# Attention with a ternary feed-forward part: 24 instead of 32 gate tiles for the first token group alone, with stores, load places and transform order moved

## The chip, the cores and the metric

The kernel runs on all 8 cores of one Trainium2 chip, 1024 of the 8192 tokens on each. The time is device microseconds of the slowest core, and the figure compared is the median over runs.

## The reference, cut to what matters

Layer norm, gated linear attention and its output projection come first; the change does not touch what they compute. What it moves is the feed-forward part:

```python
def fwht(x): ...                       # normalised Walsh-Hadamard transform along the last axis
def act_quant(x):                      # per token, 8 bit
    scale = 127.0 / jnp.clip(jnp.max(jnp.abs(x), axis=-1, keepdims=True), EPS)
    return jnp.clip(jnp.round(x * scale), -128.0, 127.0) / scale
def weight_quant(w):                   # ternary, one scale for the whole matrix
    scale = jnp.clip(jnp.mean(jnp.abs(w)), EPS)
    return jnp.clip(jnp.round(w / scale), -1.0, 1.0) * scale
def h_bitlinear(x, w):
    return jnp.einsum('bsh,oh->bso', act_quant(fwht(x)), weight_quant(w))
...
x = x + _layernorm(_L0_attn_ref(_layernorm(x), ...))
h = _layernorm(x)
gate, up = h_bitlinear(h, w_gate), h_bitlinear(h, w_up)      # 2048 -> 8192
x = x + _layernorm(h_bitlinear(silu(gate) * up, w_down))     # 8192 -> 2048
```

Weights come as f32, so each core reads every tile of w_gate, w_up and w_down from HBM (1 MB per tile of 128 x 2048, 64 tiles per matrix), sums |w| of the whole matrix before the first use of it, and makes ternary tiles.

## The kernel before

The 1024 tokens of a core are two groups of 512. After the attention part (to about 685 us) come the output projection (the "wo" steps -32 to -1), the gate/up steps 0 to 191 and 112 down steps. One weight tile times one group of tokens is a unit: 16 matmuls of 128x512 (L978 for gate and up, L986 for down).

STEPS_GU is the order of the gate/up steps, set by NS = 32: steps 0 to 31 take gate tiles 0 to 31 for group 0 alone, while group 1 is still in its attention output and its transform; steps 32 to 63 gate tiles 32 to 63 for both groups; steps 64 to 127 up tiles 32 to 63 (both) and 0 to 31 (group 0 alone) in turn; steps 128 to 191 gate and up tiles 0 to 31 for group 1 alone. The ternary tiles that are needed a second time are stored to HBM by POOL (tern_gu, L1932) and read back by ACT's DMA queue (L1766).

A load goes from HBM to one of eight load places (wfb0 to wfb7; SP's queue, L1958). Either it is a tile: ACT scales it to int8 in place (scale, L1749), DVE clamps it to -1, 0, 1 into one of six ring entries tq0 to tq5 (clamp, L1323), and PE takes it from there. Or it is a sum: ACT takes |w| and its sum (weight_abs, L1552), and the tile is dropped. A function entry_table plans at build time which job has which place at which step: in steps 0 to 9 places 0 to 2, in steps 10 to 125 places 0 to 6 (3 to 6 lie in the buffer of x1, the attention's residual sum, which is saved to HBM first). Sixteen down tiles (d0, d3, ... d45) are made ahead, in steps 164 to 186: they take a ring entry, are stored to HBM (tern_d) and read back when the down steps need them. Each engine runs its steps' instructions in the written order; a late one holds all behind it on that engine. ACT runs in a step first its scales and sums in the planner's order, then its part of the transforms and the copies (beside_first), then the sigmoids of the gate (L1843).

Before a matrix product the tokens of a group go through a transform (class Transform, four of them, XF): T0 and T1 for the inputs of the two groups (4 quads of 4 x 128 rows), T2 (called T8 in the code, at step T8 = 129) and T3 (T9 = 194) for the down inputs (16 quads). Each is: hadamard matmuls per quad on PE (L927, with ACT evacuating, L1789), pairs of add and subtract on DVE (L1349, L1352), absolute values on ACT (L1796), maxima and a fold on DVE (L1360, L1366, L1368), a transpose on PE (L938) and columns of scales, a broadcast over the partitions, and per quad a quantise on DVE (L1426) and a widening copy on ACT (L1801). The layer norm ahead of T0 and T1 gives xhat on DVE (L1339), which PE transposes (L911) and ACT evacuates (L1781). The steps at which each part runs come out of a small planner in Transform, from how much spare time (vfree, afree) it is told there is.

x1 (4 MB per core) is stored by POOL in one DMA (L1927) once all eight chunks of 128 rows are there.

## Time and profile before

| | us |
|---|---|
| median of 3 runs (2475.63 to 2477.81) | 2476.88 |
| the profiled execution | 2474.06 |
| its span on the slowest cores (0 and 4) | 2472.5 |
| TensorE busy in it | 2197.2 |
| VectorE busy | 1197.0 |
| ScalarE busy | 1275.0 |

All rows below are of core 4. In a table of windows each row has a stretch in us, its length, the busy time of PE, PEld, DVE, ACT and POOL with the number of instructions in brackets, then PE's granted clock as a share of full speed, the mean busy share of the DMA engines and GB/s. In a timeline a row has the start, the time it took (of all the instructions it puts together), engine, line, operation, output and inputs, count, and in square brackets how long the engine idled before it and what released it. The steps' starts were found by counting the matmuls: step 0 at 837.7, step 24 at 996.5, step 32 at 1034.5, step 64 at 1283.7, step 128 at 1615.2, step 145 at 1754.3, the first down step at 1951.3.

### The profile page before, as it was taken

How to read it: one execution, taken by the hardware profiler on the slowest of the kernel's cores; microseconds unless marked ns; L12 is line 12 of the kernel's file. 1: busy time of each engine (PE TensorE's matmuls, PEld its weight loads, DVE VectorE, ACT ScalarE, POOL GpSimd, SP SyncE). 2: the span in 40 equal slices, each digit the busy share in tenths (PEclk: the TensorE clock that was granted, in tenths of full speed). 3: DMA queues.
4: the chain of work that ended last, by engine and by line, in shares of the span. 5: the costliest groups of instructions: out<-in, count | busy, mean ns of one | idle time of the engine just before them, and what ended most of it. 6: DMA issues, size and time to landing. Idle time of an engine off the chain costs nothing.

```text
span 2472.5 us, 31018 instructions; the slowest of 8 cores (2458.3 to 2472.5 us)
## 1 busy us (share of the span) xinstructions
PE 2197.2 (89%) x10648; PEld 1019.2 (41%) x10648; DVE 1197.0 (48%) x1676; ACT 1275.0 (52%) x1344; POOL 80.3 (3%) x148
## 2 busy tenths in 40 slices
PE   2865999999889686788999999988988899999998
PEld 1432444555444232333444444433433344444443
DVE  4543133455555746433544444425667657770125
ACT  3623465443443656687775555454556655760141
POOL 0000000000000001000000000000000000000000
PEclk9987999999899798999999999999999999999999
DMA  7754779879960358899999999854676645742346
GB/s 213 259 184 169 209 181 263 222 199 218 224 170 2 131 198 296 253 338 337 340 341 314 312 313 314 279 215 145 210 241 216 223 141 167 261 151 77 111 153 205
DMA packets 96124, 543.67 MB, mean 220 GB/s; under 512 B 11296, under 2 KB 11936, under 8 KB 41698
## 3 DMA queue, kind: packets, MB, share of 16 engines
q1 hardware_dynamic: 62354, 440.57, 52.4%
q0 software_dynamic: 15184, 67.55, 11.7%
q10 hardware_dynamic: 18432, 33.56, 4.3%
q8 instruction: 89, 1.46, 0.2%
q14 instruction: 65, 0.53, 0.1%
HBM read 533.68 MB, written 41.94 MB: 233 GB/s over the span
## 4 chain that ended last, share of the span: by engine, by line
PE 68%; DMA 10%; DVE 8%; issue 7%; ACT 6%; ACTq 0%; DVEq 0%; POOL 0%; SPq 0%; POOLq 0%
PE ps L978 26%; PE ps L986 16%; PE ps L927 5%; DMA wfb<-wut 4%; PE ps L759 4%; PE ps L780 4%; PE ps L864 3%; ACT wfb L1749 3%; PE ps L727 2%; PE ps L658 1%; PE ps L702 1%; DMA xin<-x_own 1%; PE ps L739 1%; DMA wq_s<-wq 1%; DVE P L1506 1%
## 5 line engine op out<-in xcount | busy, mean ns | idle before, releaser
L978 PE MATMUL ps<-xq,tq 128*128 128x512 bf16 x4096 | 917.1, 386 | 64.1 <-DVE P L1506 25.1
L978 PEld LDWEIGHTS ps<-xq,tq 128*128 128x128 fp8e4 x4096 | 403.9, 99 | 573.0 <-issue 113.8
L1749 ACT ACTIVATE wfb<-wfb,is_col 128x2048 int8<-128x2048 f32 x192 | 381.9, 1996 | 180.7 <-DMA wfb<-wut 92.1
L1552 ACT ACTIVATE wfb<-wfb 128x2048 f32<-128x2048 f32 x175 | 333.8, 1908 | 149.6 <-DMA wfb<-wut 62.8
L986 PE MATMUL ps<-tq,P 128*128 128x512 fp8e4 x1664 | 367.6, 381 | 7.2 <-ACT P L1760 4.1
L1323 DVE TENSOR_SCALAR tq<-wfb 128x2048 fp8e4<-128x2048 int8 x192 | 234.8, 1223 | 278.2 <-ACT wfb L1749 180.3
L986 PEld LDWEIGHTS ps<-tq,P 128*128 128x128 bf16 x1664 | 163.4, 98 | 206.8 <-issue 13.6
L1513 DVE SCALAR_TENSOR_TENSOR P<-ps,s,P 128x512 f16<-128x512 f32 x128 | 96.1, 751 | 251.4 <-PE ps L978 251.0
L1843 ACT ACTIVATE sig_scr<-P 128x512 f16<-128x512 f16 x128 | 77.8, 624 | 203.3 <-DVE P L1506 203.2
L927 PE MATMUL ps<-P,hi_t 128*128 128x512 f16 x640 | 149.5, 383 | 27.7 <-ACT P L1789 23.1
L1506 DVE TENSOR_TENSOR P<-ps,bc_g 128x512 f16<-128x512 f32 x128 | 87.8, 686 | 68.9 <-PE ps L978 68.9
L780 PE MATMUL ps<-xT,wg_s 128*128 128x512 bf16 x512 | 121.0, 391 | 0.0
L1789 ACT ACTIVATE P<-ps 128x512 f16<-128x512 f32 x144 | 82.9, 595 | 71.1 <-PE ps L927 71.1
L864 PE MATMUL ps<-wo_s,P_T 128*128 128x512 bf16 x512 | 115.3, 385 | 3.2 <-DVE P_T L1167 2.1
L759 PE MATMUL ps<-wv_s,xT 128*128 128x512 bf16 x512 | 114.9, 379 | 0.9 <-DVE kq L1139 0.9
L927 PEld LDWEIGHTS ps<-P,hi_t 128*128 128x128 f16 x640 | 61.7, 98 | 107.7 <-issue 36.5
L986 PE MATMUL ps<-tq,xq 128*128 128x512 fp8e4 x384 | 85.3, 379 | 0.0
L1760 ACT ACTIVATE P<-ps,deq 128x512 f16<-128x512 f32 x24 | 16.2, 686 | 122.6 <-PE ps L986 122.6
L1490 DVE TENSOR_TENSOR P<-P,sig_scr 128x512 f16<-128x512 f16 x128 | 53.5, 418 | 52.4 <-ACT sig_scr L1843 52.4
L864 PEld LDWEIGHTS ps<-wo_s,P_T 128*128 128x128 bf16 x512 | 50.4, 99 | 65.0 <-issue 8.4
L1426 DVE TENSOR_TENSOR P<-P 128x2048 int8<-128x2048 f16 x34 | 76.6, 2285 | 0.4
L780 PEld LDWEIGHTS ps<-xT,wg_s 128*128 128x128 bf16 x512 | 50.7, 101 | 58.2 <-issue 6.8
(198 smaller groups left out, 1914.0 us busy)
## 6 DMA issues: line engine op xcount, KB each, us to landing
wfb<-wgt SPq DMA_DIRECT2D x128, 1024.0 KB, 9.0
wfb<-wut SPq DMA_DIRECT2D x128, 1024.0 KB, 10.6
wfb<-wdt SPq DMA_DIRECT2D x128, 1024.0 KB, 7.2
tern_gu<-tq POOLq DMA_DIRECT2D x64, 256.0 KB, 7.7
tq<-tern_gu ACTq DMA_DIRECT2D x64, 256.0 KB, 4.8
tq<-tern_d ACTq DMA_DIRECT2D x64, 256.0 KB, 2.7
tern_d<-tq POOLq DMA_DIRECT2D x48, 256.0 KB, 6.7
xin<-x_pre SPq DMA_DIRECT2D x8, 1024.0 KB, 10.4
```

Source lines behind the costliest of these rows:

```text
L759: mm = t.matmul(out=ps[r % 3][:, 0:512], lhsT=xT[:, j, c * 128:(c + 1) * 128], rhs=wv_s[d][:, j, :], start=(j == 0), stop=(j == 15))
L780: mm = t.matmul(out=ps[r % 3][:, 0:512], lhsT=wg_s[h % 2][:, j, oc * 128:(oc + 1) * 128], rhs=xT[:, j, half * 512:(half + 1) * 512], start ...
L864: mm = t.matmul(out=ps[u % 4][:, 0:512], lhsT=P_T[G][:, pj(G, j), ci * 128:(ci + 1) * 128], rhs=wo_s[cb][:, j, :], start=(j == 0), stop=(j ...
L927: mm = t.matmul(out=ps[4 + u % 3][:, 0:512], lhsT=hpm_t[:, neg * 128:(neg + 1) * 128], rhs=src[:, j * 512:(j + 1) * 512], start=(j == 0), ...
L978: mm = t.matmul(out=ps[k % 4][:, 0:512], lhsT=tq[e.slot][:, j, :], rhs=xq[g][:, j, :], start=(j == 0), stop=(j == 15))
L986: mm = t.matmul(out=ps[bank][:, 0:512], lhsT=XQ_DST[2 + g][k4][:, kk * 512 + tok * 128: kk * 512 + tok * 128 + 128], rhs=w[:, kk * 512:(kk ...
L1323: v.tensor_scalar(out=tq[e.slot][:].rearrange("p j c -> p (j c)"), in0=wfb[e.job.slot][:].bitcast(I8T)[:, 0:D], scalar1=1.0, scalar2=-1.0, ...
L1506: tok = own(v.tensor_tensor(out=P, in0=ps[k % 4][:, 0:512], in1=bc_g[g][:], op=OP.mult), s_gue)
L1513: own(v.scalar_tensor_tensor(out=P, in0=ps[k % 4][:, 0:512], scalar=s127[:, 1:2], in1=P, op0=OP.mult, op1=OP.mult), s_gue)
L1552: s.activation(out=w, in_=w, func=AF.Abs, accum_out=scol[:, j.col:j.col + 1]).then_inc(s_wab, 1)
L1749: s.activation(out=w.bitcast(I8T)[:, 0:D], in_=w, func=AF.Copy, scale=is_col[:, m:m + 1]).then_inc(s_wsc, 1)
L1789: s.activation(out=SLOTS[x.n][x.out[q]][:, jo * 512:(jo + 1) * 512], in_=ps[4 + u % 3][:, 0:512], func=AF.Copy).then_inc(s_hbe, 1)
```

## The change

NS is 24 instead of 32. So steps 0 to 23 take gate tiles for group 0 alone, steps 24 to 63 gate tiles for both groups, steps 64 to 127 have 40 up tiles for both and 24 for group 0 alone, and group 1 alone has steps 128 to 175. The down steps begin at step 176. The ring entries stored for reading again fall from 64 to 48 gate and up tiles.

x1 is stored in eight DMAs, each behind its chunk. Load places 0 to 5 are open from step 5 to step 125 (place 6 isn't used any more), and what waited for the one store waits for all eight. Four more |w| sums run in the attention part, in the wo steps up to -13.

The sixteen down tiles made ahead no longer take a ring entry: clamp_early writes them into the second half of their own load place, POOL stores them from there, and the next load into the place waits for that store (s_es). They are planned at steps 150 to 172. ACT runs scales first, then beside_first, then the sums.

The transforms are planned with a lag: a pair runs at the earliest a step after its hadamard's evacuation, and columns two steps after the fold instead of one. T0's fold moves from step -5 to -7 and its columns from -4 to -5. T1's statistics run at -12, -6, -4, 0 (before -12, -8, -4, 0), xhat at 0, 0, 1, 2 (1, 1, 2, 2), transposes at 1, 2, 3, 4 (2, 2, 3, 3), hadamards at 5 to 8 (4 to 7), fold at 16 (15), columns at 18 (16), quantise at 19 to 22 (17 to 20). T2's fold is at 172 (176), columns at 174 (177), quantise two per step at 175 to 182 (one per step at 178 to 193).

```diff
-NS = 32
+NS = 24
...
-SUMS_ATT = "av" * 5 + "vav" * 6 + "a" * (6 + 8 + 40 + 6)
+SUMS_ATT = "av" * 5 + "vav" * 6 + "a" * (6 + 8 + 40 + 10)
...
-    for a, b in zip(alone, both):
-        steps += [("u", b, (0, 1)), ("u", a, (0,))]
+    for i, b in enumerate(both):
+        steps.append(("u", b, (0, 1)))
+        steps += [("u", a, (0,)) for a in alone if a * len(both) // NS == i]
...
+class Early:
+    def __init__(self, what):
+        self.what, self.job, self.stored, self.nstore = what, None, True, 0
...
+    def add_early(what, slots):
+        first[what] = Early(what)
+        add_job(what, None, "t", slots)
+        jobs[-1].early, first[what].job = first[what], jobs[-1]
...
-        slots = (0, 1, 2) if s < 10 or s >= FIRST_C + 24 else (0, 1, 2, 5, 6)
-        if 10 <= s < FIRST_C - 2:
-            slots = (0, 1, 2, 3, 4, 5, 6)
+        slots = (0, 1, 2, 3, 4, 5) if 5 <= s < FIRST_C - 2 else (0, 1, 2)
+        if FIRST_C - 2 <= s < FIRST_C + 24:
+            slots = (0, 1, 2, 4, 5) if s < FIRST_C + 8 else (0, 1, 2, 5)
...
-                add(("d", 3 * nd), None, slots)
-                ents[-1].at = s
+                add_early(("d", 3 * nd), slots)
...
-    def __init__(self, n, nq, rot, t_had, vfree, afree, base, prep=None):
+    def __init__(self, n, nq, rot, t_had, vfree, afree, base, prep=None, lag=1):
...
-            while ip < np_ and vb > 0 and self.had[self.pairs[ip][3]] < t:
+            while ip < np_ and vb > 0 and self.had[self.pairs[ip][3]] + lag <= t:
...
-                if self.t_pair[p] is None or self.t_pair[p] >= t:
+                if self.t_pair[p] is None or self.t_pair[p] + lag > t:
...
-        self.t_col = t + 1
-        self.t_bc = t + 2
-        t = t + 2
+        self.t_col = t + 2
+        self.t_bc = t + 3
+        t = t + 3
...
-               [-20 + 2 * c for c in range(4)])),
-    Transform(1, 4, 4, 4, lambda t: 1.7, lambda t: 1.7, (32, 4, 4, 3, 2, 4),
-              ([-12 + 4 * c for c in range(4)], [1, 1, 2, 2], [2, 2, 3, 3])),
-    Transform(2, 16, 2, T8, lambda t: 5.3 if t < T8 + 16 else 2.4, lambda t: 2.0,
+               [-20 + 2 * c for c in range(4)]), 0),
+    Transform(1, 4, 4, 5, lambda t: 2.0, lambda t: 1.7, (32, 4, 4, 3, 2, 4),
+              ([-12, -6, -4, 0], [0, 0, 1, 2], [1, 2, 3, 4])),
+    Transform(2, 16, 2, T8, lambda t: 5.8 if t < T8 + 16 else 2.7, lambda t: 2.3,
...
     def wait_job(h, j):
-        h.wait_ge({"a": s_wab, "v": s_wav, "t": s_ter}[j.eng], j.count)
+        if j.early:
+            h.wait_ge(s_es[j.slot], 16 * j.early.nstore)
+        else:
+            h.wait_ge({"a": s_wab, "v": s_wav, "t": s_ter}[j.eng], j.count)
+
+    def early_tile(e):
+        return wfb[e.job.slot][:].bitcast(FP8)[:, D:2 * D]
...
+        def clamp_early(e):
+            v.wait_ge(s_wsc, e.job.count)
+            v.tensor_scalar(out=early_tile(e), in0=wfb[e.job.slot][:].bitcast(I8T)[:, 0:D],
+                            scalar1=1.0, scalar2=-1.0, op0=OP.min, op1=OP.max,
+                            saturate=False).then_inc(s_ter, 1)
...
-            if step < WO1 - 4 and step % 2:
+            if step < -12 and step % 2:
                 sum_some(1)
...
             for j in jobs_of_step(step):
-                scale(j) if j.entry else weight_abs(j)
+                if j.eng == "t":
+                    scale(j)
             beside_first(step)
+            for j in jobs_of_step(step):
+                if j.eng == "a":
+                    weight_abs(j)
...
-        p.wait_ge(s_x1, NCH)
-        rows = lambda t: t.rearrange("(c p) f -> p c f", p=128)
-        p.dma_start(out=rows(x1_d), in_=x_res[:]).then_inc(s_x1s, 16)
+        for c in range(NCH):
+            p.wait_ge(s_x1, c + 1)
+            p.dma_start(out=x1_d[c * 128:(c + 1) * 128, :], in_=x_res[:, c, :]).then_inc(s_x1s, 16)
...
+            elif j.early:
+                p.wait_ge(s_ter, j.count)
+                p.dma_start(out=copy_of(j.what), in_=early_tile(j.early)
+                            ).then_inc(s_es[j.slot], 16)
...
-                y.wait_ge(s_x1s, 16)
+                y.wait_ge(s_x1s, 16 * NCH)
```

On ACT, in the steps from 129 on that carry T2's hadamards, before (wfb is a load place, with scol the |w| sum; tq<-tern_gu a copy read back; P and xq<-ps x4 the evacuation of a quad; sig_scr the sigmoid):

```order
701 L1843 ACTIVATE sig_scr_63<-P_1_44 128x512
702 L1766 DMA tq_58<-tern_gu 128x1024
703 L1552 ACTIVATE wfb_50,scol<-wfb_50 128x2048
704 L1789 ACTIVATE xq_46<-ps 128x512 x4
705 L1766 DMA tq_59<-tern_gu 128x1024
706 L1552 ACTIVATE wfb_53,scol<-wfb_53 128x2048
707 L1789 ACTIVATE P_0_43<-ps 128x512 x4
708 L1843 ACTIVATE sig_scr_64<-P_1_44 128x512
```

and after:

```order
719 L1804 DMA tq_57<-tern_gu 128x1024
720 L1827 ACTIVATE xq_46<-ps 128x512 x4
721 L1590 ACTIVATE wfb_50,scol<-wfb_50 128x2048
722 L1885 ACTIVATE sig_scr_63<-P_1_44 128x512
723 L1804 DMA tq_58<-tern_gu 128x1024
724 L1827 ACTIVATE xq_46<-ps 128x512 x4
725 L1590 ACTIVATE wfb_52,scol<-wfb_52 128x2048
726 L1804 DMA tq_59<-tern_gu 128x1024
```

The sum has moved from ahead of the four evacuations to behind them, still ahead of the sigmoid.

On POOL, where the early down tiles begin, before (tq is a ring entry, wfb a load place):

```order
99 L1932 DMA tern_gu<-tq_61 128x2048
100 L1932 DMA tern_gu<-tq_57 128x2048
101 L1932 DMA tern_d<-tq_61 128x2048
102 L1932 DMA tern_d<-tq_57 128x2048
103 L1932 DMA tern_d<-tq_59 128x2048
```

and after:

```order
82 L1974 DMA tern_gu<-tq_59 128x2048
83 L1974 DMA tern_gu<-tq_56 128x2048
84 L1978 DMA tern_d<-wfb_50 128x2048
85 L1978 DMA tern_d<-wfb_48 128x2048
86 L1978 DMA tern_d<-wfb_49 128x2048
87 L1978 DMA tern_d<-wfb_50 128x2048
```

The stores of early tiles now come out of load places 0 to 2 (wfb_48 to wfb_50), and each place comes back after three.

On DVE, where T2's quantise (L1426, after: L1462) meets the first down steps, before (L1323 clamps a tile, L1513 multiplies a unit of up into the gate, L1490 the silu, L1349 the first pair of T3):

```order
1119 L1426 TENSOR_TENSOR P_0_43<-P_0_43 128x2048
1120 L1323 TENSOR_SCALAR tq_61<-wfb_48 128x2048
1121 L1513 SCALAR_TENSOR_TENSOR P_1_44<-ps,s,P_1_44 128x512
1122 L1426 TENSOR_TENSOR P_0_43<-P_0_43 128x2048
1123 L1323 TENSOR_SCALAR tq_56<-wfb_49 128x2048
1124 L1490 TENSOR_TENSOR P_1_44<-P_1_44,sig_scr_65 128x512
1125 L1513 SCALAR_TENSOR_TENSOR P_1_44<-ps,s,P_1_44 128x512
1126 L1426 TENSOR_TENSOR P_0_43<-P_0_43 128x2048 x2
1127 L1323 TENSOR_SCALAR tq_58<-wfb_50 128x2048
1128 L1323 TENSOR_SCALAR tq_59<-wfb_55 128x2048
1129 L1349 TENSOR_TENSOR xq_47<-xq_47 128x2048
```

and after:

```order
1104 L1353 TENSOR_SCALAR tq_59<-wfb_48 128x2048
1105 L1549 SCALAR_TENSOR_TENSOR P_1_44<-ps,s,P_1_44 128x512
1106 L1452 COPY P_0_43<-ps 128x512
1107 L1462 TENSOR_TENSOR P_0_43<-P_0_43 128x2048 x2
1108 L1353 TENSOR_SCALAR tq_60<-wfb_49 128x2048
1109 L1526 TENSOR_TENSOR P_1_44<-P_1_44,sig_scr_65 128x512
1110 L1549 SCALAR_TENSOR_TENSOR P_1_44<-ps,s,P_1_44 128x512
1111 L1462 TENSOR_TENSOR P_0_43<-P_0_43 128x2048
1112 L1462 TENSOR_TENSOR P_0_43<-xq_46,P_0_43 128x2048 x2
1113 L1462 TENSOR_TENSOR P_0_43<-P_0_43 128x2048
1114 L1353 TENSOR_SCALAR tq_56<-wfb_50 128x2048
1115 L1462 TENSOR_TENSOR P_0_43<-xq_46,P_0_43 128x2048
```

Before, the last two of sixteen quads are quantised in the first two down steps (x2 after the last multiply of up); now the last multiply of up (1110) has only two behind it and fourteen ahead of it in the queue.

## Rows read from the trace of the kernel before

**Rows 1.** Table of windows, cut at the steps' starts, and two pieces inside.

```profile
837.70:996.50 158.80, 111.61 (x522) 50.35 (x521) 86.90 (x114) 95.11 (x87) 15.24 (x25) 0.89 0.70 238
996.50:1034.50 38.00, 28.89 (x128) 11.90 (x129) 17.33 (x25) 20.19 (x16) 4.34 (x8) 1.00 0.84 269
1034.50:1283.70 249.20, 229.82 (x1026) 101.22 (x1027) 106.22 (x170) 193.41 (x192) 0.54 (x1) 0.97 0.99 334
1120.00:1160.00 40.00, 31.79 (x130) 13.20 (x129) 13.17 (x21) 29.82 (x33) 0.00 (x0) 0.91 1.00 331
1200.00:1235.00 35.00, 35.00 (x163) 15.84 (x162) 18.08 (x29) 26.84 (x27) 0.00 (x0) 1.00 0.99 336
1283.70:1615.20 331.50, 331.50 (x1537) 150.29 (x1536) 141.94 (x159) 179.93 (x120) 16.81 (x31) 1.00 0.89 309
1615.20:1754.30 139.10, 120.36 (x529) 52.19 (x528) 55.45 (x59) 73.94 (x107) 0.00 (x0) 0.96 0.47 160
1754.30:1951.30 197.00, 173.18 (x762) 75.73 (x761) 145.34 (x162) 121.83 (x93) 8.68 (x16) 0.94 0.68 230
1951.30:2472.50 521.20, 502.75 (x2311) 226.34 (x2309) 247.37 (x227) 219.49 (x196) 17.35 (x32) 0.99 0.49 163
```

**Rows 2.** Timeline of all engines in two of steps 24 to 31.

```profile
1010.71 3.61 PE L978 MATMUL ps<-xq,tq 128*128 128x512 bf16 x16 [1.13 <-DVE tq L1323]
...
1011.20 0.63 ACT L1843 ACTIVATE sig_scr<-P 128x512 f16<-128x512 f16 x1 [2.22 <-DVE P L1506]
1011.74 1.99 ACT L1749 ACTIVATE wfb<-wfb,is_col 128x2048 int8<-128x2048 f32 x1
1013.96 1.23 DVE L1323 TENSOR_SCALAR tq<-wfb 128x2048 fp8e4<-128x2048 int8 x1 [2.58 <-ACT wfb L1749]
1015.11 0.68 DVE L1506 TENSOR_TENSOR P<-ps,bc_g 128x512 f16<-128x512 f32 x1
...
1015.45 3.61 PE L978 MATMUL ps<-xq,tq 128*128 128x512 bf16 x16 [1.13 <-DVE tq L1323]
```

**Rows 3.** Timeline of ACT and PE in the hadamard steps.

```profile
1644.52 1.91 ACT L1552 ACTIVATE wfb<-wfb 128x2048 f32<-128x2048 f32 x1
...
1648.28 0.60 ACT L1789 ACTIVATE P<-ps 128x512 f16<-128x512 f32 x1 [0.29 <-PE ps L927]
...
1664.27 1.67 PE L927 MATMUL ps<-P,hi_t 128*128 128x512 f16 x4 [3.14 <-ACT P L1789]
```

**Rows 4.** Timeline of DVE in steps 153 to 156.

```profile
1784.29 1.23 DVE L1352 TENSOR_TENSOR P<-P 128x2048 f16<-128x2048 f16 x1
1785.69 0.69 DVE L1506 TENSOR_TENSOR P<-ps,bc_g 128x512 f16<-128x512 f32 x1 [0.17 <-PE ps L978]
...
1792.60 0.69 DVE L1506 TENSOR_TENSOR P<-ps,bc_g 128x512 f16<-128x512 f32 x1 [0.17 <-PE ps L978]
```

**Rows 5.** Timeline of PE from step 165 to the first down step.

```profile
1840.37 6.09 PE L978 MATMUL ps<-xq,tq 128*128 128x512 bf16 x16 [5.53 <-DMA tq<-tern_gu]
...
1919.87 15.96 PE L978 MATMUL ps<-xq,tq 128*128 128x512 bf16 x64 [6.28 <-DMA tq<-tern_gu]
...
1956.86 3.73 PE L986 MATMUL ps<-tq,P 128*128 128x512 fp8e4 x11 [2.83 <-DVE P L1513]
```

**Rows 6.** Timeline of PE around the columns of T0 and T1.

```profile
819.26 0.59 PE L938 MATMUL ps<-hi_t,P 128*128 128x128 f16 x4 [9.53 <-DVE P L1368]
...
861.63 1.01 PE L911 MATMUL ps<-hi_t,P 128*128 128x128 f16 x8 [7.08 <-ACT P L1781]
...
957.26 0.58 PE L938 MATMUL ps<-hi_t,P 128*128 128x128 f16 x4 [11.83 <-DVE P L1368]
```

**Rows 7.** Timeline of DVE and ACT: T0's quantise and widening copies.

```profile
829.83 8.90 DVE L1426 TENSOR_TENSOR P<-P 128x2048 int8<-128x2048 f16 x4
...
832.21 1.91 ACT L1801 ACTIVATE xq<-P 128x2048 bf16<-128x2048 int8 x1 [1.38 <-DVE P L1426]
```

**Rows 8.** DMA issues in 840 to 870: KB each, median us to landing.

```profile
x_d<-x_res POOLq DMA_DIRECT2D x1, 4096.0 KB, 23.8
```

**Rows 9.** DMA issues of the page, section 6: KB each, median us to landing.

```profile
wfb<-wdt SPq DMA_DIRECT2D x128, 1024.0 KB, 7.2
...
tern_d<-tq POOLq DMA_DIRECT2D x48, 256.0 KB, 6.7
```

33 lines of the change are left out of this document (23 added, 10 removed).

## The prediction, made before the changed kernel ran

> **What bounds the kernel now.** I read first the table of busy times cut at the starts of the steps [rows 1], found by counting the matmuls in the trace. A column of PE busy below the length of its stretch is what can be won there. Between 1283.7 and 1615.2 PE is busy for the whole 331.5 us, with 96 units (16 matmuls of 128x512), so one unit is 3.45 us, and no other edit than less PE work could shorten that stretch. Everywhere else in the gate/up part PE loses time: by units of 3.45 the stretch of steps 0 to 23 (158.8 us) has 82.8 us of units, steps 24 to 63 (38.0 + 249.2 = 287.2 us) have 8 + 64 units = 248.4 us, steps 128 to 144 (139.1 us) have 17 units and 16 hadamard quads of the same size = 113.9 us, steps 145 to 191 (197.0 us) have 47 units = 162.2 us. That is 38.8, 25.2 and 34.8 us lost in the last three, by idle time and by the lower granted clock that follows it.
>
> Then I asked at each place which wait ends last. In steps 24 to 31, which work for group 0 alone, a step takes 4.74 us (from 1010.71 to 1015.45): it is a ring of work in fixed order, ACT's scale of 2.0 us, DVE's clamp behind it (2.58 us of waiting), PE's unit behind the clamp (1.13 us), and ACT's sigmoid of the gate [rows 2]. PE has 3.45 us of work in it. Steps 34 to 48 are ended by DMA: at 331 GB/s, DMA share 1.00, PE has 31.8 of 40 us; from step 49, with one |w| sum per step less, PE is full at 336 GB/s [rows 1]. Steps 128 to 144: PE waits up to 3.14 us for the ACT evacuations of the hadamard, which stand behind a 1.91 us |w| sum [rows 3]. Steps 145 to 191: DVE has almost no gap, 0.17 us per two steps, while the pairs of the transform run [rows 4], and later PE waits for copies of ternary tiles and DVE [rows 5].
>
> **1. Steps up to 24.** The number of units until step 24 stays. What moves is transforms. T0's fold runs two steps earlier, and PE's wait of 9.53 us for it at 819.26 [rows 6] gets more cover. DVE behind it has its quantise until 838.73 [rows 7], so that not all of it comes forward: I take -4.5 (0 to -9.5). T1's xhat and transposes are spread over steps 0 to 4 instead of 1 to 3. The waits of 7.08 us and the like there [rows 6] come from a chain that stays in order, so 0 (-7 to +6). T1's columns come two steps after the fold instead of one; PE's wait of 11.83 us [rows 6] gets one more step of 4.74 us and a lighter queue in front: -9 (0 to -11.8). Places 3 to 5 open at step 5 once x1 is stored. The store of 4 MB took 23.8 us in one piece [rows 8]; in eight pieces seven are written before the last chunk of x1 is there, so the wait at step 5 is not longer than that at step 10. Sum -13.5 (-6 to -22).
>
> **2. Steps 24 to 63.** Eight gate tiles move from "alone" to "both groups", so all 40 steps have two units: 80 units, 276.0 us. The ring of work, 4.74 us for one unit with one load, takes with one sum more (1.9) and a second evacuation (0.7) some 7.3 us at worst where the loads stand ready, against 6.9 of PE; two units on PE let the next scale start earlier, so I count it as hidden. DMA: I count 81 loads in these steps instead of 86 (four sums go to the attention part). 81 x 1.05 MB over 280 us is 304 GB/s, below the 336 at which PE was full [rows 1]. I add 4 us, a widening (1.91) and its unit being late at the seam, twice. After: 280; before: 287.2 with 27.6 us less work. As the 8 units leave steps 128 on, I write the gain as lost time: 38.8 to 4, -34.8 (-20 to -38).
>
> **3. Steps 64 to 127.** 40 steps of two, 24 of one: 104 units, 359 us, PE full before and after; 99 loads and 23 stores are 306 GB/s, as before 309 [rows 1]. Lost time 0 (0 to +15).
>
> **4. Group 1 alone.** From 64 steps to 48, with 16 units (55.2 us) gone that parts 2 and 3 have taken on. In the hadamard steps the sum now stands behind ACT's four evacuations. ACT has 4 x 0.6 + 1.9 + 0.6 = 4.9 us in a step of 6.9 [rows 3], so it is free when the next quad comes; I leave 5 of the 25.2 us lost, for the steps in which DVE takes three pairs: -20. In steps 145 to 175 the rest of the transform is as large as before (each pair is 2 x 1.23 us, DVE [rows 4]) but has 31 instead of 47 steps. One round of two steps with a pair in each takes DVE 6.74 of 6.91 us (1785.69 to 1792.60), as much as PE's two units, and the early clamps (1.2 each) come on top from step 150. The ends: DVE's 145.3 us of the stretch [rows 1] less 14 quantisings that move behind (31) and the evacuations of 16 units (about 15) is 99, less than PE's 31 units, 107 us, so nothing need be lost; or the same 34.8 us are lost as before, since the chain through ACT, DVE and PE in each step is the same, and a few us more. I take 34, the nearest row being the stretch itself: 141 us. Of what makes up the loss, the waits for copies of 5.53 and 6.28 us [rows 5] should be gone, since the early tiles no longer take ring entries, and the time goes into the early tiles' own cycle: store 6.7, load 7.2 [rows 9], scale 2.0, clamp 1.2, issue 0.5, 17.6 us per place, three places. At 150 to 153 a place is asked for again after three steps (14 us), so ACT waits 3.5 to 4.7 us there once. -3.6 for the seam (2.83 us at 1956.86 [rows 5]). Sum -23.6 (-48 to +1).
>
> **5. Down steps.** T8's quantising is planned at steps 175 to 182, and the first down step is 176: 14 of the 16 quads fall into down steps, each 2.23 us on DVE and 1.91 on ACT [rows 7]. ACT then has 4 x 0.6 + 2 x 1.91 + 2.0 in two steps of three, 7.5 us per step, against 6.9 on PE. From step 178 on the hadamard of T9 asks for ACT too, and waits for it the first time. The trace of before has no place where the two meet. The ends are 0, if the queues even out over the steps, and seven steps of 10 us (+22), if each unit of PE waits for both quads' way through ACT and DVE. I take +9: 0.6 us of ACT in each of seven steps (4), and one wait of 5 for the first hadamard.
>
> The sum is -13.5 - 34.8 + 0 - 23.6 + 9 = -62.9. The profiled execution took 2474.06 us, 0.1% less than the median of the runs shown, so I put the sum at the median: 2476.9 - 62.9 = 2414.
>
> **Rivals.**
> *(a) The early tiles hold up everything; slower.* An early tile now frees its place only when its store has landed; ACT's next scale in that place stands in its order ahead of all later evacuations and sigmoids, and PE's units wait for those. The 16 tiles go through three places, five cycles in a row between steps 150 and 172, for which the steps give some 100 us. With the landing at L, the five cycles take 5 x (10.9 + L): 88 us at 6.7 [rows 9]. Over L = 9.1 each further us costs 5; the whole gain is used up at L = 22, and at 23.8, as the store of x1 took [rows 8], the sum is +11, 2488. Against it: stores of this size landed in 6.7 us in a stretch where DVE was 74% busy [rows 1, 9]. The Trainium skill, page "SBUF — State Buffer", section "Who interferes with whom", gives a mechanism by which L could rise: DVE in its two-port modes locks GpSimd out, and a DMA issued from GpSimd waits for its descriptors meanwhile. By that rule these stores, issued from POOL beside a DVE that is nearly full, are the ones to suffer, and the time is that of this rival; the trace, with its 6.7 us, does not bear it out so far. Chance 0.05.
> *(b) Six places are too few for the loads.* Before, seven places held the loads of steps 10 to 125; now six. If the rate falls by the same share, 336 x 6/7 = 288 GB/s: steps 24 to 63 take 295 us (+15), steps 64 to 127 take 381 (+22): 2451. It decides if a load takes over about six steps' share of time to come round. Against it: PE was full with a rate of 309, not 336, for most of the time, and the places lay idle then. 0.13.
> *(c) T8 too late.* With 16 steps fewer the chain fold, columns, broadcast and quantise meets the first down step, and PE waits for most of a quad's way, each two steps. If each of the first seven down steps takes 10 instead of 6.9 us, that is 21.7 instead of the 9 counted, and half a wait like that of 11.83 us at step 16 [rows 6] comes at the seam: +18.6, 2433. 0.15.
> *(d) The rings are hidden throughout.* Lost time in steps 145 to 175 falls to 10 and part 5 to 0: 2381. 0.07.
> *(e) It doesn't do what it says:* loads are as late in steps 24 to 48 as before because DMA was the limit whatever the units; then part 2 gives -10 only, 2439. 0.08. The forecast itself has the remaining 0.52.
>
> **How the numbers follow.** The forecast's own range, from half the bounds of parts 1, 4 and 5, is 2396 to 2430. (b) and (e) reach 2451, (d) 2381; leaving out (a) and the outer part of (d) gives the range 2384 to 2452. Two measurements of this kernel can be told apart from about 0.2%, 5 us: only (a), or several cases together, comes near 2472: faster 0.92, same 0.02, slower 0.06.
>
> **What would show it.** Right: step 24 starts near 983; steps 24 to 63 take about 280 us with PE over 97% busy, no DMA share of 1.00; the hadamard steps 128 to 144 take about 119; the first down matmul comes near 1880 (1951.3 less 13.5, 34.8 and 23.6); the early stores land in about 7 us; the down part is some 9 us longer than 521. Wrong: a wait of ACT for loads into places 0 to 2 between steps 150 and 172 (a); DMA share at 1.00 or ACT waiting for loads in steps 64 to 127 (b); PE waiting for DVE or ACT by over 20 us in the first seven down steps (c).

## The result, and the profile after

The changed kernel takes 2413.0 us (median of three, 2411.6 to 2415.2) against 2476.9 us (2475.6 to 2477.8); the ratio is 0.9744, with a 95% interval of 0.9721 to 0.9766. The forecast was 2414. The profiled execution took 2413.0 us, its slowest core 2411.4. Runs in which one die held a lower clock are left out of these figures and of all that follow. All rows are of core 4 (span 2409.9 us), unless another is named.

The stretches between the same steps as in [rows 1]: columns are start and end, length, busy time of PE, PEld, DVE, ACT and POOL (instructions), PE's granted clock, DMA share, GB/s. The rows are steps 0 to 23, 24 to 63, 64 to 127, 128 to 144, 145 to 175 and the down part.

```profile
837.30:981.40 144.10, 110.15 (x521) 49.84 (x520) 83.06 (x111) 88.83 (x83) 14.79 (x25) 0.95 0.68 230
981.40:1264.10 282.70, 278.60 (x1284) 125.68 (x1282) 133.88 (x211) 215.73 (x212) 0.54 (x1) 0.99 0.90 314
1264.10:1623.20 359.10, 359.10 (x1665) 162.84 (x1664) 147.96 (x167) 199.87 (x140) 12.44 (x23) 1.00 0.91 313
1623.20:1741.70 118.50, 114.45 (x529) 51.45 (x528) 55.45 (x59) 72.87 (x106) 0.00 (x0) 1.00 0.50 162
1741.70:1883.50 141.80, 116.60 (x506) 50.24 (x505) 109.78 (x131) 78.20 (x55) 9.34 (x18) 0.95 0.67 225
1883.50:2409.90 526.40, 506.95 (x2310) 227.13 (x2310) 268.80 (x234) 237.11 (x206) 16.61 (x31) 0.98 0.49 161
```

PE now has 278.6 of 282.7 us in steps 24 to 63, where DMA share was 0.99 from step 32 on and is 0.90, and 114.5 of 118.5 in the hadamard steps, at a granted clock of 1.00 instead of 0.96. By units of 3.45 us, as in the forecast, steps 24 to 63 lose 6.7 us (before 38.8), the hadamard steps 4.6 (25.2), steps 145 to 175 lose 34.8 (34.8). The down part is 5.2 us longer. The 0.90 is a mean. Within these steps there are stretches in which the DMA engines and PE are full at once:

```profile
1050.00:1100.00 50.00, 50.00 (x234) 22.67 (x232) 25.57 (x40) 39.70 (x41) 0.00 (x0) 1.00 1.00 341
```

The timeline of PE around the transforms of T0 and T1 and the seam at step 24, which answers [rows 6]:

```profile
808.60 0.38 PE L968 MATMUL ps<-hi_t,P 128*128 128x128 f16 x4 [1.92 <-DVE P L1404]
819.31 2.04 PE L977 MATMUL ps<-P,cf_t 128*128 128x512 f32 x2 [6.87 <-DVE P L1411]
...
950.34 0.53 PE L968 MATMUL ps<-hi_t,P 128*128 128x128 f16 x4 [5.29 <-DVE P L1404]
960.69 2.05 PE L977 MATMUL ps<-P,cf_t 128*128 128x512 f32 x2 [4.83 <-DVE P L1411]
...
990.81 9.62 PE L1008 MATMUL ps<-xq,tq 128*128 128x512 bf16 x36 [3.17 <-ACT xq L1839]
```

T0's wait of 9.53 us for the fold has become 1.92 for the fold and 6.87 for the broadcast behind it. T1's 11.83 has become 5.29 and 4.83. In step 24 PE waits 3.17 us for a widening copy of T1.

The timeline of DVE in one round of two steps, of those from 158 to 170 (L1542 evacuates a gate unit, L1396 is a maximum, L1359 the clamp of an early down tile):

```profile
1818.79 0.68 DVE L1542 TENSOR_TENSOR P<-ps,bc_g 128x512 f16<-128x512 f32 x1
...
1822.22 1.23 DVE L1396 TENSOR_TENSOR xq<-xq,P 128x2048 f16<-128x2048 f16 x1 [2.41 <-ACT P L1834]
1824.05 1.23 DVE L1359 TENSOR_SCALAR wfb<-wfb 128x2048 fp8e4<-128x2048 int8 x1 [0.60 <-ACT wfb L1787]
...
1827.06 0.68 DVE L1542 TENSOR_TENSOR P<-ps,bc_g 128x512 f16<-128x512 f32 x1
```

and of ACT in the same round (sigmoid, absolute value, scale):

```profile
1819.62 0.63 ACT L1885 ACTIVATE sig_scr<-P 128x512 f16<-128x512 f16 x1 [2.08 <-DVE P L1542]
...
1820.16 1.89 ACT L1834 ACTIVATE P<-P 128x2048 f16<-128x2048 f16 x1
...
1821.96 1.99 ACT L1787 ACTIVATE wfb<-wfb,is_col 128x2048 int8<-128x2048 f32 x1
```

The round takes 8.27 us (1818.79 to 1827.06), PE needs 6.9 of it. DVE waits for ACT, then ACT for DVE: this is a part of what still loses time in steps 145 to 175. In all, PE is idle there for 19.6 us on this core: 6.7 for DVE behind such rounds, 5.7 for copies, 4.2 for the fold of T2, and the rest in shorter waits.

The first down step and one hadamard step behind it, on PE:

```profile
1883.46 9.84 PE L1016 MATMUL ps<-tq,P 128*128 128x512 fp8e4 x32 [5.47 <-ACT P L1839]
...
1898.41 1.02 PE L957 MATMUL ps<-P,hi_t 128*128 128x512 f16 x4 [2.52 <-ACT xq L1827]
...
1914.84 1.02 PE L957 MATMUL ps<-P,hi_t 128*128 128x512 f16 x4 [0.77 <-ACT P L1827]
```

The widening copies do hold PE at the seam, 5.47 us; then PE waits once for the evacuation of T3's first hadamard, 2.52 us, and after that less than a us in some steps. On other cores the two are the other way round: on cores 1, 3 and 5 2.48 at the seam and 5.3 to 5.5 at the hadamard.

The landing of the down tiles' loads and of the early tiles' stores in 1755 to 1885 (KB each, median us to landing):

```profile
wfb<-wdt SPq DMA_DIRECT2D x18, 1024.0 KB, 6.8
...
tern_d<-wfb POOLq DMA_DIRECT2D x16, 256.0 KB, 4.9
```

### The profile page after: what moved, and what is told of

Read it like the earlier page. It is cut to its first block, busy times and chain, and to the rows that moved or that the text cites. A ratio compares the mean times of both kernels' runs of the same rounds, so it can differ in the third digit from the quotient of the medians.

```text
span 2411.4 us, 30893 instructions; the slowest of 8 cores (2391.5 to 2411.4 us)
## 1 busy us (share of the span) xinstructions
PE 2179.6 (90%) x10648; PEld 1016.2 (42%) x10648; DVE 1196.5 (50%) x1676; ACT 1273.7 (53%) x1344; POOL 74.7 (3%) x139
## 4 chain that ended last, share of the span: by engine, by line
PE 73%; DVE 8%; DMA 7%; issue 5%; ACT 5%; ACTq 0%; DVEq 0%; POOL 0%; SPq 0%; POOLq 0%
PE ps L1008 31%; PE ps L1016 18%; PE ps L957 5%; PE ps L789 4%; PE ps L810 3%; PE ps L894 2%; PE ps L757 2%; DMA xin<-x_own 2%; ACT wfb L1787 2%; PE ps L769 2%; PE ps L732 1%; PE ps L688 1%; DMA wfb<-wut 1%; DMA wq_s<-wq 1%; ACT P L1834 1%
## 5 line engine op out<-in xcount | busy, mean ns | idle before, releaser
L1008 PE MATMUL ps<-xq,tq 128*128 128x512 bf16 x4096 | 903.1, 382 | 24.0 <-DVE tq L1353 8.2
L1353 DVE TENSOR_SCALAR tq<-wfb 128x2048 fp8e4<-128x2048 int8 x176 | 214.9, 1222 | 269.1 <-ACT wfb L1787 174.2
L957 PE MATMUL ps<-P,hi_t 128*128 128x512 f16 x640 | 147.6, 380 | 21.4 <-ACT P L1827 14.5
L1542 DVE TENSOR_TENSOR P<-ps,bc_g 128x512 f16<-128x512 f32 x128 | 87.8, 686 | 69.5 <-PE ps L1008 69.5
L1462 DVE TENSOR_TENSOR P<-P 128x2048 int8<-128x2048 f16 x34 | 76.2, 2282 | 0.4
L789 PEld LDWEIGHTS ps<-wv_s,xT 128*128 128x128 bf16 x512 | 50.0, 98 | 56.0 <-issue 1.4
## 6 DMA issues: line engine op xcount, KB each, us to landing
xin<-x_pre SPq DMA_DIRECT2D x8, 1024.0 KB, 10.3
```

The source lines that it names most:

```text
L789: mm = t.matmul(out=ps[r % 3][:, 0:512], lhsT=xT[:, j, c * 128:(c + 1) * 128], rhs=wv_s[d][:, j, :], start=(j == 0), stop=(j == 15))
L957: mm = t.matmul(out=ps[4 + u % 3][:, 0:512], lhsT=hpm_t[:, neg * 128:(neg + 1) * 128], rhs=src[:, j * 512:(j + 1) * 512], start=(j == 0), ...
L1008: mm = t.matmul(out=ps[k % 4][:, 0:512], lhsT=tq[e.slot][:, j, :], rhs=xq[g][:, j, :], start=(j == 0), stop=(j == 15))
L1353: v.tensor_scalar(out=tq[e.slot][:].rearrange("p j c -> p (j c)"), in0=wfb[e.job.slot][:].bitcast(I8T)[:, 0:D], scalar1=1.0, scalar2=-1.0, ...
L1542: tok = own(v.tensor_tensor(out=P, in0=ps[k % 4][:, 0:512], in1=bc_g[g][:], op=OP.mult), s_gue)
```

## The experiments

The attention part ahead lets step 0 begin anywhere from 822 to 842 us, while the length of a stretch changes less from core to core. In the changed kernel it is 0.3 us in steps 0 to 23, nothing in steps 64 to 144, 0.8 us in steps 24 to 63, 2.8 in the down part, but 7 us in steps 145 to 175 (134.6 to 141.7). In the kernel before, steps 24 to 63 differ by 4.4 us (284.8 to 289.2), and "wo" takes 152.5 us on some cores and 154.4 on others. So the experiments are read by stretches, in us: medians over the six cores whose matmuls are all in the trace. "wo" is from the first matmul of the output projection to step 0, over all eight cores. "sum" is the median of wo and that of the time from step 0 to the end together, so it can differ by up to 1.5 from the sum of a row. In steps 145 to 175 four kernels that differ from the changed one only ahead of step 145 (a_oldt01, a_x1ten, a_sums88, a_stats8) have 134.8 to 136.0 where it has 136.7 itself, so a median there is good to some 2 us.

| kernel | wo | 0-23 | 24-63 | 64-127 | 128-144 | 145 to down | down | sum |
|---|---|---|---|---|---|---|---|---|
| before | 152.6 | 158.7 | 287.3 | 331.5 | 138.9 | 198.6 | 522.0 | 1789.3 |
| after | 155.1 | 144.0 | 282.3 | 359.1 | 118.5 | 136.7 | 528.6 | 1724.2 |
| b_order | 153.4 | 158.7 | 287.5 | 331.5 | 118.2 | 199.1 | 522.1 | 1769.6 |
| b_ns24 | 154.3 | 158.8 | 286.5 | 359.1 | 139.4 | 142.8 | 531.8 | 1773.1 |
| a_oldorder | 155.4 | 143.9 | 282.5 | 359.1 | 140.5 | 137.9 | 527.7 | 1747.1 |
| a_ns32 | 155.2 | 144.0 | 284.1 | 331.5 | 118.2 | 198.9 | 516.7 | 1748.6 |
| a_ring | 155.2 | 144.1 | 282.2 | 359.1 | 118.5 | 143.1 | 529.1 | 1731.2 |
| a_oldt01 | 155.9 | 158.4 | 278.9 | 359.1 | 118.6 | 136.0 | 528.9 | 1736.1 |
| a_x1ten | 155.2 | 144.0 | 282.2 | 359.1 | 118.5 | 134.8 | 528.2 | 1721.8 |
| a_late1 | 155.2 | 143.9 | 282.3 | 359.1 | 118.5 | 147.6 | 527.5 | 1734.7 |
| a_maxlate | 155.1 | 144.9 | 282.2 | 359.1 | 118.5 | 139.6 | 528.6 | 1728.6 |
| a_sums88 | 152.1 | 143.8 | 290.6 | 359.1 | 118.5 | 135.5 | 527.9 | 1728.2 |
| a_stats8 | 152.7 | 146.3 | 282.8 | 359.1 | 118.5 | 135.5 | 528.0 | 1721.7 |
| a_absfirst | 152.7 | 146.2 | 282.1 | 359.1 | 118.5 | 128.1 | 525.7 | 1713.9 |

**ACT's order alone, on the kernel before (b_order).**

```diff
             for j in jobs_of_step(step):
-                scale(j) if j.entry else weight_abs(j)
+                if j.entry:
+                    scale(j)
             beside_first(step)
+            for j in jobs_of_step(step):
+                if not j.entry:
+                    weight_abs(j)
```

> The kernel before, with one part of the change alone: in a step ACT runs its scales, then its part of the transforms, then the |w| sums. Theory: the hadamard steps 128 to 144 lost 25 us because the evacuations of each quad stood behind a sum of 1.9 us; they fall from 139 to about 119 us, and the whole from 2477 to 2457 (2453 to 2462), with nothing else moved by more than 2 us. Rival: these steps are ended by DVE's three pairs in some of the steps; then they fall by less than 8 us and the whole stays above 2469.

The ratio is 0.9899 (0.9873 to 0.9925), with times of 2451.9 and 2455.4. The hadamard steps in the table of windows of this kernel:

```profile
1610.60:1728.90 118.30, 114.53 (x530) 51.41 (x529) 55.44 (x59) 72.94 (x106) 0.00 (x0) 1.00 0.56 190
```

20.8 us less than [rows 1] has, and no other stretch moves by more than 1. The rival falls.

**ACT's old order, on the changed kernel (a_oldorder).** The same lines the other way round.

> The changed kernel with ACT's old order (scales and sums as planned, then the transforms). Theory: the hadamard steps go from 118.5 to about 139 us, the whole from 2414 to 2434 (2429 to 2439), all other stretches within 2 us. Rival (with the pairs planned a step after the evacuation, the order doesn't matter any more): under +8, below 2422.

2429.9 to 2436.5, ratio to before 0.9817 (0.9785 to 0.9849). Groups of instructions on PE in the hadamard steps (busy us, mean ns, then idle time before them and its releaser), of this kernel:

```profile
L957 PE MATMUL ps<-P,hi_t 128*128 128x512 f16 x256 | 60.5, 384 | 19.0 <-ACT P L1827 15.9 <-ACT xq L1827 3.1
```

and of the changed kernel:

```profile
L957 PE MATMUL ps<-P,hi_t 128*128 128x512 f16 x256 | 58.3, 379 | 4.0 <-ACT P L1827 4.0
```

The wait for the evacuations is back, 15 us of it, and with it the lower clock, 0.95: 22 us in all. So the order is worth 20.7 to 22 us, whether T2's pairs are planned one way or the other, and the rival falls.

**32 gate tiles again (a_ns32).**

```diff
-NS = 24
+NS = 32
...
-                wait_job(v, [j for j in JOBS if j.slot == 3 + oc // 8][-1])
+                for j in [j for j in JOBS if j.slot == 3 + oc // 8][-1:]:
+                    wait_job(v, j)
```

> The changed kernel with 32 gate tiles for group 0 alone instead of 24, all else as changed. Theory: steps 24 to 63 lose again what they lost before (38.8 us against 6.7), the last transform is quantised ahead of the first down step again and gives 5 back; with one place fewer than the kernel before had, the DMA-bound steps 34 to 48 may lose a little more: 2442 (2436 to 2455). Rival: DMA limits steps 24 to 63 whatever the units, and the 24 is worth less than 10: below 2424.

2436.8 to 2443.8, ratio 0.9847 (0.9825 to 0.9868). In windows, steps 24 to 63 and the down part:

```profile
988.50:1274.80 286.30, 259.89 (x1156) 113.80 (x1155) 125.56 (x195) 209.61 (x202) 4.88 (x9) 0.97 0.93 314
...
1925.60:2441.00 515.40, 500.90 (x2311) 225.97 (x2309) 238.82 (x221) 211.39 (x191) 16.92 (x32) 0.99 0.48 164
```

By the medians, steps 24 to 63 lose 284.1 - 248.4 = 35.7 us, against 6.3 with 24 tiles; the down part is 11.9 shorter; steps 145 on lose 7 more (36.7 against 29.7). Together the 24 is worth 24.4 us. The rival falls: at the same 314 GB/s PE has 276 us of units in these steps with 24 tiles and 248 with 32.

**24 gate tiles on the kernel before, with only what they need (b_ns24).**

```diff
-NS = 32
+NS = 24
...
-    for a, b in zip(alone, both):
-        steps += [("u", b, (0, 1)), ("u", a, (0,))]
+    for i, b in enumerate(both):
+        steps.append(("u", b, (0, 1)))
+        steps += [("u", a, (0,)) for a in alone if a * len(both) // NS == i]
...
+        slots = (0, 1, 2, 3, 4, 5) if 10 <= s < FIRST_C - 2 else (0, 1, 2)
+        if FIRST_C - 2 <= s < FIRST_C + 24:
+            slots = (0, 1, 2, 4, 5) if s < FIRST_C + 8 else (0, 1, 2, 5)
...
-lambda t: 5.3 if t < T8 + 16 else 2.4, lambda t: 2.0,
+lambda t: 5.8 if t < T8 + 16 else 2.7, lambda t: 2.3,
```

> The kernel before with 24 gate tiles for group 0 alone, and of the rest only what this needs: the new order of the up steps, the numbers of T2's plan (else it isn't ready by the first down step) and no place 6 (it lies where group 1's gate tiles are now written earlier). ACT's order, the ring for early tiles, the single x1 store, places from step 10 and T0 and T1 stay. Theory: steps 24 to 63 come to 284 us with 80 units, the hadamard steps stay at 139, steps 0 to 23 at 158.7, steps 145 to 175 at about 142, down at 528: from step 0 to the end 1637 - 29 (steps 24 to 63) - 7 (145 on) + 7 (down) = 1608, the whole 2447 (2440 to 2456). Rival: without the places from step 5 and the earlier T1, step 24 finds T1 unfinished and waits 10 us or more for it: 2457 and above.

2455.6 to 2458.5, ratio 0.9931 (0.9915 to 0.9946): 17 us, not 30. Neither theory is right. Steps 24 to 63 came to 286.5 where 284 was expected, which still takes 28.4 off their lost time; but steps 145 on gained 1 us in lost time instead of the 7 of the sum (the 142 us expected for them were right, but the 7 does not follow from them), and the down part lost 9.8 instead of 7. The rival's wait for T1 isn't there, only smaller ones in steps 24 to 31 (1.95 us in the row):

```profile
1032.34 7.07 PE L979 MATMUL ps<-xq,tq 128*128 128x512 bf16 x31 [1.95 <-DVE P L1507]
```

So the 24 alone gives 17 us, and 24 beside the other parts. Most of the difference lies in steps 145 on: 142.8 us here, and 143.1 in a_ring below, the other kernel that has 24 tiles and the ring, against 136.7. With 32 tiles the ring makes no difference there (198.6 with it before, 198.9 without it in a_ns32): these 6 to 7 us come only where both parts stand together.

**Early tiles in ring entries (a_ring).**

```diff
...
-                add_early(("d", 3 * nd), slots)
+                add(("d", 3 * nd), None, slots)
+                ents[-1].at = s
...
```

> The changed kernel with the sixteen early down tiles made in ring entries again, as before the change. Theory: their entries push the copies of ternary tiles together, so waits of PE for copies like the 5.53 and 6.28 us of before return in steps 150 to 175: +8 (+3 to +14), 2422. Rival: the early tiles' stay in their load places, until their store has landed, costs as much as the ring did: 0 or faster, 2408 to 2416.

2417.1, 2419.3 and 2434.6, ratio 0.9778 (0.9728 to 0.9829); steps 145 on are 6.4 us longer. The units of these steps on PE, first of this kernel:

```profile
L1009 PE MATMUL ps<-xq,tq 128*128 128x512 bf16 x497 | 117.6, 400 | 19.2 <-DMA tq<-tern_gu 19.1 <-issue 0.2
```

then of the changed one:

```profile
L1008 PE MATMUL ps<-xq,tq 128*128 128x512 bf16 x497 | 115.2, 393 | 12.5 <-DVE P L1549 6.7 <-DMA tq<-tern_gu 5.7
```

The waits for copies are 19.1 us with the ring and 5.7 without; half of what goes is taken by waits for DVE. Both rows are of core 4; how the waits divide changes from core to core (on core 3 of the changed kernel 8.5 us for copies and 1.6 for DVE, on core 5 1.6 and 6.6). The rival falls.

**T0 and T1 as planned before (a_oldt01).**

```diff
...
-        self.t_col = t + 2
-        self.t_bc = t + 3
+        self.t_col = t + 1 + int(n > 1)
+        self.t_bc = t + 2 + int(n > 1)
...
-    Transform(1, 4, 4, 5, lambda t: 2.0, lambda t: 1.7, (32, 4, 4, 3, 2, 4),
-              ([-12, -6, -4, 0], [0, 0, 1, 2], [1, 2, 3, 4])),
+    Transform(1, 4, 4, 4, lambda t: 1.7, lambda t: 1.7, (32, 4, 4, 3, 2, 4),
+              ([-12 + 4 * c for c in range(4)], [1, 1, 2, 2], [2, 2, 3, 3])),
```

> The changed kernel with the old plan of T0 and T1 (statistics, xhat, transposes, hadamards, columns one step after the fold), T2 and T3 as changed. Theory: the 14.7 us of steps 0 to 23 are these plans' work; they come to 155 (152 to 159) instead of 144, while the steps before 0 get 2.6 us shorter, since the wait for T0's columns had only moved to its broadcast: 2422 (2418 to 2427). Rival: the gain of steps 0 to 23 comes from the load places open at step 5; then steps 0 to 23 stay under 148.

2420.3 to 2425.8, ratio 0.9794 (0.9778 to 0.9810). Steps 0 to 23 are 158.4, as before the change to 0.3 us, with the old waits on PE:

```profile
848.47 2.72 PE L942 MATMUL ps<-hi_t,P 128*128 128x128 f16 x24 [6.47 <-DVE P L1376]
858.26 1.01 PE L942 MATMUL ps<-hi_t,P 128*128 128x128 f16 x8 [7.08 <-ACT P L1820]
...
953.52 0.58 PE L969 MATMUL ps<-hi_t,P 128*128 128x128 f16 x4 [11.83 <-DVE P L1405]
```

So the plan is worth 14.4 us there, of which steps 24 to 63 take 3.4 back, since T1's last copy comes later. The steps before 0 did not get shorter: that part of the theory fell.

**Places 3 to 5 from step 10, and x1 stored in one DMA (a_x1ten).** The expectation speaks of x1 still stored by chunks; the run put the single store back as well.

```diff
-        slots = (0, 1, 2, 3, 4, 5) if 5 <= s < FIRST_C - 2 else (0, 1, 2)
+        slots = (0, 1, 2, 3, 4, 5) if 10 <= s < FIRST_C - 2 else (0, 1, 2)
...
-        for c in range(NCH):
-            p.wait_ge(s_x1, c + 1)
-            p.dma_start(out=x1_d[c * 128:(c + 1) * 128, :], in_=x_res[:, c, :]).then_inc(s_x1s, 16)
+        p.wait_ge(s_x1, NCH)
+        rows = lambda t: t.rearrange("(c p) f -> p c f", p=128)
+        p.dma_start(out=rows(x1_d), in_=x_res[:]).then_inc(s_x1s, 16)
...
```

> The changed kernel with load places 3 to 5 open from step 10 instead of step 5 (x1 still stored by chunks). Theory: loads are not what ends steps 5 to 9, ACT and the hadamards of T1 are: +2 (0 to +5) in steps 0 to 23, 2416. Rival: the places are what shortened steps 0 to 23: +10 or more, 2424 and above.

2408.6 and 2412.0. Steps 0 to 23 take 144.0 us in both: the places opened earlier and the chunked store, undone together here, are worth nothing that can be seen.

**The early tiles' stores one tile later (a_late1).**

```diff
             elif j.early:
-                p.wait_ge(s_ter, j.count)
+                p.wait_ge(s_ter, j.count + 1)
```

> The changed kernel with one cost added: POOL issues the store of an early down tile only when the next tile's clamp is done, so that a load place comes free one tile later. It prices the place's cycle of which the forecast's rival made +74. By that working a place is asked for again after three tiles, and with the store 6.6 us later two tiles take load 6.8, scale 2.0, clamp 1.2, store 4.9 and the issue 0.5 at least, 15.4 us and some; now they take 13.3 (99.6 us from the first store to the last for 15): steps 145 to 175 get 15 to 25 us longer, 2434 (2428 to 2440). Rival: ACT and DVE have so much idle time there (ACT is busy for 78 of 142 us) that the delay is absorbed: under +5, below 2420.

2421.0 to 2425.3, ratio 0.9792 (0.9774 to 0.9810); steps 145 on take 147.6 us, 10.9 more. ACT's scales in these steps, of this kernel:

```profile
L1787 ACT ACTIVATE wfb<-wfb,is_col 128x2048 int8<-128x2048 f32 x18 | 35.8, 1996 | 15.7 <-DMA wfb<-wdt 15.6
```

and of the changed one:

```profile
L1787 ACT ACTIVATE wfb<-wfb,is_col 128x2048 int8<-128x2048 f32 x18 | 35.7, 1992 | 9.5 <-DMA wfb<-wdt 9.5
```

The rows are of core 4. The other cores of the changed kernel wait less, 1.6 to 3.0 us, and those of this one as long, 15.1 to 19.9 on the six cores whose matmuls are all in the trace. The places do set the pace when their stores are late, but a us of delay costs less than the working said: both theory (15 to 25) and rival (under 5) missed. The first store was issued at 1762.2 and the last at 1872.5, 7.35 us apart on average, less than the 7.7 of the working; loads and stores landed faster than priced. DMA issues in 1740 to 1875 of this kernel:

```profile
wfb<-wdt SPq DMA_DIRECT2D x16, 1024.0 KB, 5.9
...
tern_d<-wfb POOLq DMA_DIRECT2D x16, 256.0 KB, 3.0
```

A delay of one tile, 6.6 us in each of five cycles, would be 33 us; a third of it was paid.

**Maxima behind the evacuations (a_maxlate).**

```diff
...
                 gate_up(step)
+                maxima(XF[1], step)
+                maxima(XF[2], step)
                 continue
```

> The changed kernel with DVE's maxima of T1 and T2 behind the step's evacuations instead of ahead of them. In steps 158 to 170 of the changed kernel DVE idles 2.42 us per two steps ahead of a maximum, for ACT's absolute value, with PE's evacuation queued behind it, and a round of two steps takes 8.27 us against 6.9 on PE. Theory: the wait leaves the round; steps 145 to 175 fall from 137 by 6 to 9 us, nothing else moves: 2406. Rival: the round is ended by ACT's scale and DVE's clamp (0.60 us of waiting in each round) or by the early tiles' places; then under 2 us.

2415.3 and 2419.2, ratio 0.9774 (0.9746 to 0.9803); the stretch did not get shorter: its median is 2.9 us longer, which is within what the cores differ by. DVE's clamps in it, and the evacuations of a gate unit that begin and end a round (L1546):

```profile
1817.10 1.23 DVE L1359 TENSOR_SCALAR wfb<-wfb 128x2048 fp8e4<-128x2048 int8 x1 [2.40 <-ACT wfb L1793]
1818.24 0.68 DVE L1546 TENSOR_TENSOR P<-ps,bc_g 128x512 f16<-128x512 f32 x1
...
1823.50 1.23 DVE L1359 TENSOR_SCALAR wfb<-wfb 128x2048 fp8e4<-128x2048 int8 x1 [3.11 <-ACT wfb L1793]
...
1826.43 0.68 DVE L1546 TENSOR_TENSOR P<-ps,bc_g 128x512 f16<-128x512 f32 x1
```

The wait ahead of the maximum went, and came back ahead of the clamp. The round takes 8.19 us instead of 8.27: it goes through ACT's sigmoid, absolute value and scale, one behind the other, and DVE's clamp and evacuations, and the maximum was not what held it. The theory fell; the rival, that the round is ended by the scale and the clamp, fits. Twice outside such rounds ACT waits for a maximum, 4.0 us in all.

**88 sums ahead of step 0 (a_sums88).**

```diff
-SUMS_ATT = "av" * 5 + "vav" * 6 + "a" * (6 + 8 + 40 + 10)
+SUMS_ATT = "av" * 5 + "vav" * 6 + "a" * (6 + 8 + 40 + 6)
...
-            if step < -12 and step % 2:
+            if step < WO1 - 4 and step % 2:
```

> The changed kernel with 88 instead of 92 sums ahead of step 0, as before the change; the planner puts the four into the steps behind 24. Theory: the output projection (first of its matmuls to step 0) took 152.5 us before and 155.1 after, and 155.9 with the old plan of T0, so the four sums of 1.9 us on ACT are what it lost: back to 152.5 (-2 to -4), and steps 24 to 63 hide the four loads: 2411. Rival: it is T0's later columns and broadcast; then no change there.

2417.2. The output projection is 3.0 us shorter, as the theory has it, but steps 24 to 63 are 8.3 longer (288.3 to 292.1 over the cores, against 282.1 to 282.9). The units there on PE, core 5:

```profile
1022.71 7.07 PE L1008 MATMUL ps<-xq,tq 128*128 128x512 bf16 x32 [2.41 <-DVE P L1542]
```

The window of steps 24 to 63, same core, has a DMA share of 0.94:

```profile
979.10:1271.20 292.10, 279.20 (x1283) 125.36 (x1282) 133.87 (x211) 223.87 (x220) 0.54 (x1) 0.99 0.94 318
```

PE waits for DVE's evacuation of a gate unit, which stands on DVE behind the clamp; the clamp waits for ACT's scale, and in steps with two sums ACT in turn waits for loads. ACT's waits for sums' and tiles' loads in these steps (us in total, times, longest), first of this kernel, then of the changed one, same core:

```profile
ACT wfb L1590 <- DMA wfb<-wut: 18.9, 22, 2.1
ACT wfb L1787 <- DMA wfb<-wgt: 6.0, 9, 1.3
...
ACT wfb L1590 <- DMA wfb<-wut: 4.1, 5, 1.0
ACT wfb L1787 <- DMA wfb<-wgt: 0.6, 2, 0.5
```

From 998.7 to 1050.0, where most of PE's waits are, DMA share is 0.99 at 335 GB/s, and a step with three 1 MB loads takes 9.48 us, which is 332 GB/s. So the steps do not hide four more loads, and the four sums, loads included, lie better ahead of step 0, by 4.0 us in the sum.

**T1's second statistics at step -8 (a_stats8).**

```diff
-              ([-12, -6, -4, 0], [0, 0, 1, 2], [1, 2, 3, 4])),
+              ([-12, -8, -4, 0], [0, 0, 1, 2], [1, 2, 3, 4])),
```

> The changed kernel with the second layer norm statistics of T1 at step -8 again instead of -6. They stand on DVE between T0's fold and its columns (811.1 to 816.2 in the changed kernel), and PE waits 6.87 us for the broadcast behind. Theory: the output projection gets 2 to 4 us shorter, from 155.1 to 152: 2411. Rival: at step -8 they hold up T0's maxima and fold by as much: no change within 1 us.

2407.9 and 2408.7, ratio 0.9738 (0.9710 to 0.9766). The projection is 2.4 us shorter, steps 0 to 23 are 2.3 longer. On PE the wait for T0's fold is back, and the one for the broadcast gone:

```profile
802.68 0.59 PE L968 MATMUL ps<-hi_t,P 128*128 128x128 f16 x4 [6.86 <-DVE P L1404]
```

Sums or statistics, taking either out of these steps gives the 2.5 us back, so it is the two together that make them longer than before. In the sum the statistics win nothing clear, since steps 0 to 23 take back the 2.3 us.

**T2's absolute values ahead of the sigmoid (a_absfirst)**, with the statistics of a_stats8.

```diff
...
+            absolutes(XF[2], step)
             if step < NGU:
                 if STEPS_GU[step][0] == "g":
                     for k, g in UNITS[step]:
                         s.wait_ge(s_gue, k + 1)
```

> The changed kernel with T1's second statistics at step -8 (as before the change; worth -2.4 us ahead of step 0 and +2.2 in steps 0 to 23 when tried alone) and with T2's absolute values on ACT ahead of the step's sigmoid instead of behind it. In steps 158 to 170 a round of two steps takes 8.27 us: DVE's gate evacuation, ACT's sigmoid, absolute value and scale, DVE's clamp; ACT idles 2.1 us in each round ahead of the sigmoid. Moving DVE's maxima behind the evacuations did not shorten the round (137 to 139 us), since then ACT waits for the maxima. Theory: ahead of the sigmoid the absolute value fills ACT's idle time; ACT has 6.4 us in a round, PE 6.9: steps 145 to 175 fall from 136 by 5 to 9 us, the whole to 2406. Rival: the absolute value waits there for DVE's maximum of the same step, and the sigmoid with it: no gain, or some us longer.

2397.5 to 2401.1, ratio 0.9676 (0.9632 to 0.9721): faster than both kernels. Steps 145 on take 128.1 us, 7.4 less than a_stats8. ACT in a round:

```profile
1809.79 0.63 ACT L1890 ACTIVATE sig_scr<-P 128x512 f16<-128x512 f16 x1 [0.28 <-DVE P L1542]
...
1812.22 2.00 ACT L1787 ACTIVATE wfb<-wfb,is_col 128x2048 int8<-128x2048 f32 x1 [1.80 <-DMA wfb<-wdt]
```

The idle time ahead of the sigmoid is 0.28 us instead of 2.08; in this round ACT waits for an early tile's load instead, and the round is no shorter. Three rounds further on it is: 6.49 us from one evacuation of a gate unit on DVE to the next, where the changed kernel has 8.2.

```profile
1833.82 0.68 DVE L1542 TENSOR_TENSOR P<-ps,bc_g 128x512 f16<-128x512 f32 x1
...
1840.31 0.69 DVE L1542 TENSOR_TENSOR P<-ps,bc_g 128x512 f16<-128x512 f32 x1
```

So the absolute value of 1.9 us was part of what held the round, and the theory holds. The rival, that the absolute value waits for DVE's maximum, shows once, with 1.0 us on core 4.

## Why the prediction was right

The sum was -62.9. On core 4 the spans differ by 62.6 (2472.5 to 2409.9), by the medians of the table by 65.1. That the whole came within a few us is in part luck: the terms below missed by 1.6, 2.7, 3.0 and 3.8 us on core 4, two of them up and two down, and 3.0 us of this core's difference lie in the attention part ahead (the projection began at 685.2 and at 682.2), whose length differs by more than that between the cores of one kernel. What was right is where the time was lost and what bound it in steps 24 to 63, in the hadamard steps and at the seam.

Undoing one part at a time from the changed kernel costs 22.9 (order), 24.4 (24 tiles), 7.0 (ring) and 11.9 (T0, T1), together 66.2. That this is near 65.1 does not show that the parts are independent. The 7 us of steps 145 on stand in two of the four terms, since they need both the 24 tiles and the early tiles out of the ring; the four sums ahead of step 0 are worth another 4.0 (a_sums88); and the down part is 5.3 us shorter in a_ns32 than in the kernel before, with 32 tiles in both, by something that none of the four undoes.

1. Steps up to 24: -13.5 was said, -15.1 measured on core 4, of which -3.0 is the attention part, +2.6 the projection and -14.7 steps 0 to 23. The terms were each wrong, and that their sum came near is luck. T0's -4.5 did not come: of the 9.53 us, 8.79 were still waited for, since the wait for the fold went on to the broadcast, behind statistics that had been moved between the two on DVE; and the projection became 2.5 us longer by the medians, though only 0.7 longer than the slower cores of the kernel before. T1's columns, -9 said, gave 1.7 us: the 11.83 became 5.29 and 4.83, as the wait went on to the broadcast here too. What shortened the steps was put at 0: the waits of the transposes fell from 16.7 to 9.0 us, and those for clamped tiles from 12.3 to 8.2. Groups of instructions on PE in steps 0 to 23, of the kernel before and then of the changed one:

```profile
L911 PE MATMUL ps<-hi_t,P 128*128 128x128 f16 x64 | 5.9, 265 | 16.7 <-ACT P L1781 10.2 <-DVE P L1339 6.5
L978 PE MATMUL ps<-xq,tq 128*128 128x512 bf16 x385 | 91.0, 395 | 12.7 <-DVE tq L1323 12.3 <-ACT xq L1801 0.4
...
L941 PE MATMUL ps<-hi_t,P 128*128 128x128 f16 x64 | 5.5, 242 | 9.0 <-DVE P L1375 5.8 <-ACT P L1819 3.2
L1008 PE MATMUL ps<-xq,tq 128*128 128x512 bf16 x384 | 89.2, 391 | 8.2 <-DVE tq L1353 8.2
```

2. Steps 24 to 63: -34.8 said, -32.1 measured; the 4 us left were 6.7, of which the seam is 3.17. The 24 tiles make most of it (29.4 by a_ns32). The sign "no DMA share of 1.00" did not come: from 1050 to 1150 the share was 1.00 at 341 to 344 GB/s, with PE full. A mean of 304 GB/s was no margin there; with the four sums back in these steps they take 8.3 us more (a_sums88).
3. Steps 64 to 127: 0 said, 0 measured, 359.1 us at 313 GB/s with six places.
4. Group 1 alone: -20 said for the hadamard steps, -20.6 measured, and shown twice by the order alone. For the rest -3.6 said. In steps 145 to 175 0 was measured on core 4, the slowest of the six cores there, and -7 by the medians. The 2.83 us of the seam did not go: the row stands in the first down steps, and PE waits there for 5.47 us on core 4. The waits for copies like those of [rows 5] fell (5.7 us after, 19.1 in a_ring). The prediction had the early tiles' own cycle in their place, with one wait of ACT of 3.5 to 4.7 us; that came as 9.5 us on core 4 (7.1 of it at once, at the end) and as 1.6 to 3.0 us on the others, while PE's new waits are for DVE, in the round of ACT and DVE. The other end of the range, the same loss by the chain through ACT, DVE and PE, had the mechanism. DVE was busy for 109.8 us, not 99, and that is already more than the 107 of PE's units. That the round could be shortened was not seen: ACT's order in it was worth another 7.4.
5. Down steps: +9 said, +5.2 measured (+6.6 by the medians); against a_ns32, where the quantising is done ahead, it costs 11.9. Fourteen of the sixteen quantisings do stand behind the last multiply of up, as the prediction has it (the sentence under DVE's listing ahead of it has the two numbers the wrong way round). The one wait of 5 us for the first hadamard came, as 2.52 us on core 4 and 5.3 to 5.5 on cores 1, 3 and 5.

The range of the forecast itself, 2396 to 2430, does not follow from half the bounds of parts 1, 4 and 5, which add up to 2393 to 2437.

Of the rivals, (a) had the right place, as a_late1 shows, but too high a price, and its condition wasn't met: the stores landed in 4.9 us on core 4, in 3.5 to 5.3 on the other five cores with all matmuls. The Trainium skill, page "SBUF — State Buffer", section "Who interferes with whom", says that DVE in its two-port modes locks GpSimd out, so that a DMA issued there waits for its descriptors. With DVE busy for 109.8 of 141.8 us and POOL issuing the stores, the trace shows no landing near the 22 us that the rival needed; whether a part of the 4.9 us is such a wait, no run here shows. (b) fell with 359.1 us at full PE, (c) with 5.47 us at the seam, 2.52 at the first hadamard and 0.77 in three later steps, 10.3 us where its sign was over 20, (d) with 29.7 us still lost in steps 145 to 175 by the medians, (e) with a_ns32.

## What to carry to other kernels

Cut the table of busy times at the starts of the stages, and price each stage in units of its own work: the lost time of each then adds up, and an edit's worth is what it takes off the stages' losses. The worths of several edits need not add up: the 24 tiles and the early tiles out of the ring won 6 to 7 us in steps 145 on only together. In a stage where two engines hand work to and fro in order, look for an instruction that stands ahead of one that the other engine waits for but doesn't itself depend on it; moving it behind (the |w| sums) or into the idle time ahead of the wait (the absolute values) gave 21 and 7 us for no work less. Moving the waiting instruction instead (the maxima) only moved the wait, since the chain of work that closes the round stayed as long (8.19 us against 8.27).

## What was not expected of the hardware

Some stretches repeat almost exactly on all cores, although each core's step 0 comes at its own time, up to 18 us apart in one execution (824.6 and 842.3 us): in the changed kernel steps 0 to 23 repeat to 0.3 us and steps 64 to 144 to less than 0.1. Others don't: steps 145 to 175 differ by 7 us from core to core, and steps 24 to 63 of the kernel before by 4.4. So a change of 3 us is clear in one stretch, lies within the spread of another, and is lost in the whole.

And transfers landed sooner in the kernel whose places set the pace: in a_late1 the 1 MB loads landed in 5.9 us and the 256 KB stores in 3.0 on core 4, against 6.8 and 4.9 in the changed kernel; on the other cores the medians are 5.7 to 6.4 and 3.0 to 4.0 against 6.1 to 6.7 and 3.5 to 5.3, so that they overlap in part. What makes them faster is not shown. A cycle priced by medians of the busier stretch comes out too long.
